# Channel attention: scores from stacked bf16 pieces, and four score banks

## The edit

Keys and values (the values already times the temperature) are each split by GpSimd into three bf16 pieces that add up to the float32 number. Each batch's pieces are stored to DRAM and loaded into two stacks of 72 partitions, on which every pair of pieces meets once; columns are ordered so that each head's 8 rows stand in the first partitions of its own slice. A head's scores are two bf16 matmuls over those 72 rows. The masked values and the copies of keys are gone. Score banks and buffers of exponentials are four instead of two, read-out follows three heads behind, the reciprocal two heads behind; the scaling of the queries moves from VectorE to GpSimd, which also splits batch b + 2, a step each four heads. Keys and values of a batch are evacuated in two instructions instead of four. All heads are written out with no loop.

```diff
+    PIECES = 3
+    STACK = PIECES * PIECES * DH
+    DEEP, LAG = 4, 3
...
+        piece_dram = nc.dram_tensor("h_piece_scratch", (B, 2 * PIECES, P, L), BF16, kind="Internal").ap()
...
-        head_mask = sb("head_mask", [P, H])
-        temp = sb("temp", [P, H])
+        b_v_temp = sb("b_v_temp", [P, D])
+        temp = sb("temp", [P, 1])
         xn = sb("xn", [P, TILES, D])
         norm = Norm(sb, sem, sb("squares", [P, TILES, D]))
         xn_t = sb("xn_t", [P, TOK])
         q_t = sb("q_t", [P, TILES, P])
-        k_all, v_all = sb("k_all", [P, TILES, D]), sb("v_all", [P, TILES, D])
-        k_b = sb("k_b", [P, 2, 2, D])
-        v_heads = sb("v_heads", [P, 2, H, L])
+        kv = sb("kv", [P, B, 2, L])
+        rest = sb("rest", [P, 2, L])
+        pieces = sb("pieces", [P, B, 2 * PIECES, L], BF16)
+        k_stack, v_stack = (sb(n, [STACK, 2, H, L], BF16) for n in ("k_stack", "v_stack"))
         q_heads = sb("q_heads", [P, 2, H, P])
-        e_b = sb("e_b", [P, 2, 2, L])
-        nmax, z_sum, z_inv = (sb(n, [P, 2, 2]) for n in ("nmax", "z_sum", "z_inv"))
+        e_b = sb("e_b", [P, DEEP, 2, L])
+        nmax, z_sum, z_inv = (sb(n, [P, DEEP, 2]) for n in ("nmax", "z_sum", "z_inv"))
         banks = ctx.enter_context(nc.psum_tensor("h_banks", [P, 8, BANK], F32))
-        s_bank = [banks[:, i, :].rearrange("p (a n) -> p a n", a=2) for i in range(2)]
-        y_bank = [banks[:, 2 + i, 0:L] for i in range(2)]
+        s_bank = [banks[:, i, :].rearrange("p (a n) -> p a n", a=2) for i in range(DEEP)]
+        y_bank = [banks[:, 4 + i, 0:L] for i in range(2)]
...
+            for b in range(B):
+                slot = b % 2
+                sp.wait_ge(split_done, b + 1)
+                sp.dma_start(piece_dram[b].rearrange("i p n -> p i n"), pieces[:, b, :, :]).then_inc(stored[b], 16)
+                sp.wait_ge(stored[b], 16)
+                after(sp, scored, (b - 1) * H)
+                rows = piece_dram[b].rearrange("i (d h) n -> (i d) (h n)", h=H)
+                for i in range(PIECES):
+                    sp.dma_start(v_stack[i * PIECES * DH:(i + 1) * PIECES * DH, slot, :, :].rearrange("p h n -> p (h n)"),
+                                 rows[PIECES * DH:2 * PIECES * DH, :]).then_inc(stacked[slot], 16)
+                    for j in range(PIECES):
+                        at = (i * PIECES + j) * DH
+                        sp.dma_start(k_stack[at:at + DH, slot, :, :].rearrange("p h n -> p (h n)"),
+                                     rows[i * DH:(i + 1) * DH, :]).then_inc(stacked[slot], 16)
 
         @block.gpsimd
         def _(pool):
+            chain = Chain(pool, pool_step)
             norm_rsqrt(nc, pool, norm)
+            pool.wait_ge(xnt_ready, 4)
             nc.gpsimd.memset(q_heads[:], 0.0).then_inc(q_zeroed, 1)
-            pool.wait_ge(loaded, 16 * len(LOADS))
-            nc.gpsimd.tensor_tensor(temp[:], temp[:], head_mask[:], ALU.mult).then_inc(temp_ready, 1)
-            pool.wait_ge(temp_ready, 1)
-
-            def body(b, slot):
-                if isinstance(b, int):
-                    pool.wait_ge(kv_ready, 2 if b == 0 else TILES)
-                after(pool, scored, b * H - H)
-                nc.gpsimd.tensor_copy(k_b[:, slot, :, :], k_all[:, bass.ds(2 * b, 2), :]).then_inc(staged, 1)
-                for g in range(4):
-                    nc.gpsimd.tensor_tensor(
-                        v_heads[:, slot, 4 * g:4 * g + 4, :],
-                        v_all[:, bass.ds(2 * b, 2), :].rearrange("p h d -> p (h d)").unsqueeze(1).to_broadcast([P, 4, L]),
-                        bcast(temp[:, 4 * g:4 * g + 4], L), ALU.mult).then_inc(staged, 1)
-
-            batches(nc.gpsimd, body)
...
+            pool.wait_ge(q_zeroed, 1)
+
+            def split(b, step):
+
+                part = pieces[:, b, :, :].rearrange("p (w i) n -> p w i n", i=PIECES)
+                if step == 0:
+                    pool.wait_ge(kv_ready, 2 * b + 2)
+                    chain.link(nc.gpsimd.tensor_copy(part[:, :, 0, :], kv[:, b, :, :]))
+                elif step == 1:
+                    chain.link(nc.gpsimd.tensor_tensor(rest[:], kv[:, b, :, :], part[:, :, 0, :], ALU.subtract))
+                elif step == 2:
+                    chain.link(nc.gpsimd.tensor_copy(part[:, :, 1, :], rest[:]))
+                else:
+                    nc.gpsimd.tensor_tensor(part[:, :, 2, :], rest[:], part[:, :, 1, :], ALU.subtract)\
+                        .then_inc(split_done, 1)
+                    pool.wait_ge(split_done, b + 1)
+
+            for b in range(2):
+                for step in range(4):
+                    split(b, step)
+            pool.wait_ge(q_ready, 4)
+            for n in range(HEADS):
+                b, m = n // H, n % H
+                pool.wait_ge(z_done, n + 1)
+                after(pool, out_done, n + 1 - H)
+                nc.gpsimd.tensor_tensor(q_heads[:, :, m, m * DH:(m + 1) * DH], q_t[:, 2 * b:2 * b + 2, m::H],
+                                        bcast(z_inv[:, n % DEEP, :], DH), ALU.mult).then_inc(q_scaled, 1)
+                if m % 4 == 3 and b + 2 < B:
+                    split(b + 2, m // 4)
...
 
-            def body(b, slot):
-                for n in range(H):
-                    act.wait_ge(max_done, b * H + (n + 1))
-                    after(act, out_done, b * H + (n - 1))
-                    for a in range(2):
-                        ins = nc.scalar.activation(e_b[:, n % 2, a, :], s_bank[n % 2][:, a, :], ACT.Exp,
-                                                   bias=nmax[:, n % 2, a:a + 1], accum_out=z_sum[:, n % 2, a:a + 1])
-                    ins.then_inc(exp_done, 1)
-
-            batches(nc.scalar, body)
+            for n in range(HEADS):
+                act.wait_ge(max_done, n + 1)
+                after(act, out_done, n + 1 - DEEP)
+                after(act, z_done, n + 1 - DEEP)
+                for a in range(2):
+                    ins = nc.scalar.activation(e_b[:, n % DEEP, a, :], s_bank[n % DEEP][:, a, :], ACT.Exp,
+                                               bias=nmax[:, n % DEEP, a:a + 1], accum_out=z_sum[:, n % DEEP, a:a + 1])
+                ins.then_inc(exp_done, 1)
 
         @block.vector
         def _(dve):
@@ -1804,86 +1825,91 @@
             dve.wait_ge(loaded, 16 * len(LOADS))
             for q in range(4):
                 dve.wait_ge(turned, q + 1)
-                nc.vector.tensor_copy(xn_t[:, q * BANK:(q + 1) * BANK], banks[:, q, :]).then_inc(xnt_ready, 1)
-            for t in range(TILES):
-                dve.wait_ge(kv_done, t + 1)
-                kv = banks[:, t % 4, 0:2 * D]
-                nc.vector.tensor_tensor(k_all[:, t, :], kv[:, 0:D], b_kv[:, 0:D], ALU.add)
-                nc.vector.tensor_tensor(v_all[:, t, :], kv[:, D:2 * D], b_kv[:, D:2 * D], ALU.add).then_inc(kv_ready, 1)
-            dve.wait_ge(q_ready, 4)
-            dve.wait_ge(q_zeroed, 1)
-
-            def scale(b, slot, m):
-
-                dve.wait_ge(exp_done, b * H + (m + 1))
-                after(dve, q_scaled, b * H + (m - 1))
-                nc.vector.reciprocal(z_inv[:, m % 2, :], z_sum[:, m % 2, :]).then_inc(z_done, 1)
-                dve.wait_ge(z_done, b * H + (m + 1))
-                after(dve, out_done, b * H + (m + 1 - H))
-                nc.vector.tensor_tensor(q_heads[:, :, m, m * DH:(m + 1) * DH],
-                                        q_t[:, bass.ds(2 * b, 2), m * DH:(m + 1) * DH],
-                                        bcast(z_inv[:, m % 2, :], DH), ALU.mult).then_inc(q_scaled, 1)
-
-            def add_y(b, slot):
+                nc.vector.tensor_copy(
+                    xn_t[:, q * BANK:(q + 1) * BANK].rearrange("p (t d h) -> p t h d", d=DH, h=H),
+                    banks[:, q, :].rearrange("p (t h d) -> p t h d", d=DH, h=H)).then_inc(xnt_ready, 1)
+            nc.vector.tensor_scalar(b_v_temp[:], b_kv[:, D:2 * D], temp[:, 0:1], None, ALU.mult).then_inc(bias_ready, 1)
+            dve.wait_ge(bias_ready, 1)
+            for b in range(B):
+                dve.wait_ge(kv_done, b + 1)
+                both = banks[:, b % 4, :].rearrange("p (a n) -> p a n", a=2)
+                nc.vector.tensor_tensor(kv[:, b, 0, :].rearrange("p (a n) -> p a n", a=2), both[:, :, 0:D],
+                                        b_kv[:, 0:D].unsqueeze(1).to_broadcast([P, 2, D]), ALU.add).then_inc(kv_ready, 1)
+                nc.vector.scalar_tensor_tensor(out=kv[:, b, 1, :].rearrange("p (a n) -> p a n", a=2), in0=both[:, :, D:2 * D],
+                                               scalar=temp[:, 0:1], in1=b_v_temp[:].unsqueeze(1).to_broadcast([P, 2, D]),
+                                               op0=ALU.mult, op1=ALU.add).then_inc(kv_ready, 1)
+            def add_y(b):
                 dve.wait_ge(out_done, b * H + H)
-                x_b = x_res[:, bass.ds(2 * b, 2), :]
-                nc.vector.tensor_tensor(x_b, x_b, y_bank[slot].rearrange("p (a n) -> p a n", a=2), ALU.add)\
```

(106 more changed lines are left out.)

## The computation

```python
x = x + _L1_attn_ref(_layernorm(x, axis=-1), Wq, bq, Wk, bk, Wv, bv, temperature)

q = (x @ Wq + bq).reshape(b, h, dh, t)      # h = 16, dh = 8, t = 256
k = (x @ Wk + bk).reshape(b, h, dh, t)
v = (x @ Wv + bv).reshape(b, h, dh, t)
attn = jnp.einsum('bhdt,bhds->bhts', k, v) * temperature
attn = jax.nn.softmax(attn, axis=-1)
out = jnp.einsum('bhdt,bhts->bhds', q, attn)
return out.reshape(b, t, d)
```

## The kernel as it stood

| what | value |
| --- | --- |
| median of the runs | 1987.69 us |
| profiled execution: time, span | 1988.91 us, 1987.1 us |
| mean granted TensorE clock, share of full | 0.938 |
| stage changed: projections and preparation | 1576.0 to 1593.4 us, TensorE busy 13.4 us, granted clock 0.77 |
| stage changed: head loop | 1593.4 to 1826.4 us |
| 1610.0 to 1826.4 us of it: busy | TensorE 211.2 us, VectorE 133.1, ScalarE 121.9, GpSimd 46.8 |
| the same stretch: granted clock | 1.00 |
| memset of `q_heads` on GpSimd | 3.51 us |
| product of 128x1024 for `v_heads` on GpSimd | mean 1.89 us |
| copy of 128x256 for `k_b` on GpSimd | mean 0.40 us |
| a load of 256 KB (`m_b_rows`), issue to landing | 3.1 us |
| a load of 3072 KB (`c_weights`), issue to landing | 12.3 us |

### One profiled run, no edit

The page is one execution under the profiler, slowest core; times in us unless marked ns, Lnnn a source line. Parts: engine busy times, 40 slices in busy tenths (PEclk is TensorE's granted clock), DMA queues, the critical chain, the costliest instruction groups (busy, mean ns, idle before and its releaser), DMA issues. The chain is left out here.

```text
span 1987.1 us, 34815 instructions
## 1 busy us (share of the span) xinstructions
PE 1702.3 (86%) x9248; PEld 1279.1 (64%) x9248; DVE 1405.1 (71%) x2527; ACT 1273.1 (64%) x3960; POOL 1099.7 (55%) x1108
## 2 busy tenths in 40 slices
PE   5699999989999997899999999888899499997824
PEld 2465565566556554588888888755688278886623
DVE  6899989999999997466666666724232566665377
ACT  4689989989998996377777777613122355555223
POOL 1289979988998995055555555704444343121014
PEclk9599999999999999999999999998899699999965
DMA  1123323333333333100000001003355200001000
GB/s 40 52 94 103 101 86 103 102 95 96 103 102 91 100 104 108 68 5 8 8 8 8 8 5 38 1 10 114 123 174 162 59 1 1 0 0 48 0 18 22
DMA packets 65605, 117.81 MB, mean 59 GB/s; under 512 B 9315, under 2 KB 25835, under 8 KB 65115
## 3 DMA queue, kind: packets, MB, share of 16 engines
q1 hardware_dynamic: 59896, 94.24, 15.7%
q0 software_dynamic: 5600, 22.30, 3.4%
HBM read 108.27 MB, written 11.15 MB: 60 GB/s over the span
## 5 line engine op out<-in xcount | busy, mean ns | idle before, releaser
L288 POOL TENSOR_TENSOR m_work<-m_du,m_b_rows 128x1024 f32<-128x1024 f32 x256 | 604.7, 2363 | 142.0 <-DVE m_work L511 70.3
L511 DVE TENSOR_TENSOR_SCAN m_work<-m_banks,m_work 128x1024 f32<-128x1024 f32 x256 | 582.6, 2276 | 3.2 <-ACT m_banks L374 2.8
L374 ACT ACTIVATE m_banks<-m_delta,m_a_neg 128x510 f32<-128x510 f32 x512 | 332.7, 683 | 33.0 <-DVE m_work L511 3.5
L616 PE MATMUL m_banks<-m_ident,m_work 128*128 128x128 f32 x2048 | 276.2, 279 | 72.3 <-DVE m_y_last L502 51.0
L616 PEld LDWEIGHTS m_banks<-m_ident,m_work 128*128 128x128 f32 x2048 | 224.3, 143 | 161.4 <-DVE m_work L511 112.0
L963 ACT ACTIVATE c_e_b<-c_banks,c_nmax 128x77 f32<-128x77 f32 (+2 forms) x768 | 242.8, 341 | 74.8 <-DVE c_nmax L1066 73.8
L625 PE MATMUL m_banks<-m_hc,m_ident 128*128 128x512 f32 x512 | 263.2, 596 | 0.4
L875 POOL TENSOR_TENSOR c_e_b<-c_e_b,c_z_inv 128x154 f32<-128x154 f32 (+2 forms) x384 | 169.4, 470 | 162.2 <-DVE c_z_inv L1075 160.3
L388 ACT ACTIVATE m_hc<-m_banks,m_c_cols 128x256 f32<-128x256 f32 x512 | 213.0, 468 | 0.9 <-PE m_banks L616 0.8
L1794 ACT ACTIVATE h_e_b<-h_banks,h_nmax 128x256 f32<-128x256 f32 x256 | 118.8, 469 | 106.4 <-PE h_banks L1868 98.9
L626 PEld LDWEIGHTS m_banks<-m_hc,m_ident 128*128 128x128 f32 x512 | 97.6, 191 | 122.9 <-issue 122.9
(11 more groups left out here) (394 smaller groups left out, 2930.1 us busy)
## 6 DMA issues: line engine op xcount, KB each, us to landing
m_b_rows<-m_b_scratch SPq DMA_DIRECT2D x256, 256.0 KB, 3.1
c_weights<-in_c_weights SPq DMA_DIRECT2D x1, 3072.0 KB, 12.3
e_x_sorted<-in_e_fill SPq DMA_DIRECT2D x1, 2838.0 KB
e_rows<-e_x_sorted SPq DMA_DIRECT2D x22, 129.0 KB, 2.2
e_y_back<-e_y_pairs SPq DMA_DIRECT2D x8, 256.0 KB, 4.9
c_weights<-in_c_band SPq DMA_DIRECT2D x1, 1771.0 KB
c_v_b<-c_v_ap_scratch SPq DMA_DIRECT2D x8, 140.0 KB
x_res<-in_x SPq DMA_DIRECT2D x1, 1024.0 KB, 5.5
```

The lines of the kernel that those rows point to most:

```text
L288: nc.gpsimd.tensor_tensor(bx[slot % 2].rearrange("p (k n) -> p k n", k=CT), du[:, :, cols], over_k(b_rows[:, slot, :]), ALU.mult).then_inc ...
L374: ins = nc.scalar.activation(time(decay[slot % 2])[:, 2 * k:2 * k + 2, 1:], time(delta[:, k, cols])[:, :, 1:], ACT.Exp, scale=a_neg[:, k, ...
L511: nc.vector.tensor_tensor_scan(state[slot], decay[slot], bx[slot], 0.0, ALU.mult, ALU.add)\
L616: ins = nc.tensor.transpose(turned_block(i)[:, k * P:(k + 1) * P], state[slot % 2][:, k * QUARTER + i * P:k * QUARTER + (i + 1) * P], iden ...
```

## On the chip

Run time went down by 2.9%.

The kernel after takes 1931.73 us (median of four runs, 1928.39 to 1934.02) against 1987.81 us of the kernel before measured beside it: a ratio of 0.9714, 95% interval 0.9697 to 0.9732. That is 56 us less. The profiled execution has a span of 1929.9 us at a mean granted clock of 0.937.

What follows compares the result with a forecast made beforehand. TensorE was taken to set the head loop's pace. At 1.26 us a head, 161 us plus some 4, the loop saves about 68; first scores come near 7 later; net 61 us less: 1927 us, range 1908 to 1952.

Steps and rivals of the forecast that it cites:

- TensorE's need: Head loop: with scores as two bf16 matmuls (0.21 us) and float32 read-out (0.86), TensorE needs 1.07 us a head, 137 for all.
- The pace above it: Head loop: read-out waits for scaled queries, their reciprocal behind the maximum of head n+2; 2.5 us for two heads, 1.26 each.
- GpSimd's splitting steps and the tail: Head loop: some 4 us added to the 161 us of the heads.
- The start: Before the head loop: first batch's keys and values must be split, stored and loaded; first scores near 7 us later.
- that load: Start of the stage: loading the first batch's 1.2 MB in twelve transfers takes about 6 us.
- The split of keys and values into pieces: Start of the stage: four GpSimd steps, about 3.6 us, behind a 3.5 us memset.
- the store: Start of the stage: storing the first batch's split keys and values takes about 3 us.
- Later batches: Head loop after the first batch: about 20 us are available for the same transfers, so they are hidden.
- The rival that was named: Head loop: TensorE granted half its clock, 2.14 us a head, 274 in all, kernel near 2035 us; slower given 0.05.

## Looking back

### Why the prediction was right, and which size was off

**The main cause.** The kernel is 56 us faster because TensorE, which was full in the head loop (busy for 211 of 216 us), lost three quarters of its time for the scores: 0.87 us a head as float32 matmuls, 0.22 us as two bf16 matmuls. With the whole change but the deeper buffers, the loop fell from 233.4 to 184.5 us and the kernel took 1945.9 us; with the buffers alone, scores in float32, the loop took 231.9 us and the kernel 1986.7 us (0.9983 of before, 0.9968 to 0.9997). With both the loop takes 167.5 us. A smaller part goes with the masked values: while GpSimd made them, VectorE's product for the scaled queries took 1.51 us instead of 0.17 and TensorE waited for it, some 8.5 us over the loop by the timeline. No run takes this alone off. It can't be the main part: 128 heads at float32's 1.73 us are 221 us, so all that is not TensorE's own work comes to 12 of the 65.9 us at most.

**TensorE's need.** The prediction put a head at 1.07 us of TensorE once the scores were bf16, 0.86 for the read-out and 0.21 for the scores. The trace after has 0.86 and 0.22, and with the read-out one head further behind heads came every 1.09 us inside a batch. The Trainium skill, FP8 and Floating Point Precision, section TensorE Precision Notes, counts a true float32 matmul as four passes; the trace agrees, 0.87 against 0.22 us for scores of the same columns.

**The pace above it.** The prediction said that the loop wouldn't reach 1.07 but about 1.26 us a head, since the reciprocal of a head stands behind the maximum of two heads later and the read-out waits for the queries scaled by it: 2.5 us for two heads. Measured are 2.55 us, with that wait at every second read-out (63 waits). With the read-out one head further behind, the wait was gone and heads came every 1.09 us inside a batch. This step holds. Its sum had a slip: the terms from the scores to the read-out (0.2, 0.69, 0.15, 0.25 and 0.2 us) add up to 1.49, not to the 1.45 it went on with; with 1.49 and TensorE's 1.07 it gives 2.56 us. On top it allowed some 4 us for GpSimd's splitting steps and the tail. The loop took 167.5 us against 165 predicted, 3.7 more than 128 heads of 1.28: about 3 are the tail (the last batch took 23.4 us, the others 20.3 to 21.3), and the first batch took up to 1 us longer than the rest, its first heads at half clock. The splitting steps cost nothing that the trace shows, so that the 4 us were right in size and only in part for the reason given.

**The start, where a size was off.** The prediction put the first scores 7 us later, with about 6 us for 1.2 MB in twelve transfers; they came 9.3 us later. The mis-sized term is that load: 13.8 us from the first issue to the first scores. The 6 us fit the two loads measured in the kernel before (256 KB landed in 3.1 us, 3072 KB in 12.3); here rows of 8 KB went to 72 partitions, 8 or 24 rows at a time. The split of keys and values into pieces (3.8 us against 3.6) and the store (2.8 against 3) were sized well; but the first load was issued 23.5 us after the stage's start, where the forecast (28.0 us of before, plus 7, less 6 for the load) puts it at 29. That hid 5.5 of the 7.8 us by which the load was undersized, and it was luck. The first keys and values were copied out of TensorE's banks from 15.6 us after the stage's start instead of 21.0, for two reasons that the prediction didn't name: they are now projected ahead of the queries, and the memset of GpSimd now waits until x is turned. In the kernel before one product of the normalization took 3.43 us instead of 0.34 while that memset ran; in the kernel after, all sixteen took 0.34 or 0.35. No run parts the two. The wait also let the granted clock fall from 1.00 to 0.50 ahead of the first heads, which the prediction hadn't counted; by the length of the first batch it cost up to 1 us.

**Later batches.** "Later batches have about 20 us for the same transfers, and are hidden" was true by luck rather than by margin. The prediction reckoned with about 6 us of loads, and they took 14.2. Splitting, store and loads end 20.7 us after a batch's start, and its sixteen heads take 20.5. TensorE waited 2.9 us for them in six batches. So the loop has two limits that lie together. With the read-out further behind alone, the kernel took 1928.3 us; with the later loads left out alone, 1929.3; with both, 1907.4 us, and TensorE was full again (a head every 1.08 or 1.09 us, but for the first few).

**The rival that was named.** Slower by a clock that falls since TensorE isn't always busy: the granted clock was 1.00 from the second batch to the end of the loop, with TensorE busy for 97.8 of 102 us from 1642 to 1744 us. In this loop it was lower only for the first heads, behind 11 us without work on TensorE. The loads of the first batch had made that gap, not a TensorE that was merely less busy.

In sum: 68 us were forecast from the loop and 65.9 came; 7 were to be given back at the start and 9.3 were; 61 forecast, 56 measured.

### What to carry to other kernels

Where TensorE is full and float32, count its passes first: pieces in bf16, stacked so that one pass takes them all, can cost a quarter. It needs a short contraction: a head has 8 rows here, so all nine pairs of pieces fit into 72 partitions. Deeper buffers were worth little until then (1.5 us of gain beside float32 scores, 17 beside bf16). When a stage gets faster, work out the next two limits and not only the next one: here an order of instructions and a chain of transfers stood within 0.2 us a batch of each other, and undoing either alone looked like no cause at all. A transfer that was far off the path is to be measured by rows and partitions like its own before it is called hidden.

### What the runs showed of the hardware

- A small product on VectorE with both inputs in SBUF took 1.51 us instead of 0.17 while GpSimd ran products of 128x1024 float32. The Trainium skill, SBUF — State Buffer, section SBUF: two separate sides, calls the port pair that the two share an exclusive lock, held for a whole instruction. The trace agrees: the product began at 1679.85 us and ended at 1681.36, about when GpSimd's first product of 1.89 us, begun at 1679.44, was over. In the kernel after, that product is on GpSimd (0.22 us), and VectorE's reciprocal stayed at 0.15 to 0.17 us beside GpSimd's splitting.
- A product of 128x128 float32 on VectorE, one of the sixteen of the normalization, took 3.43 us instead of 0.34 in the kernel before, beside GpSimd's memset of 128x4096 float32 (1573.96 to 1577.47 us). With the memset put behind them none took more than 0.35.
- Rows of 8 KB from DRAM took 0.78 us of an engine each in transfers of 8 and 24 rows, and 0.32 us each where transfers were cut over a leading dimension of three copies; 1.18 MB of them took 14.2 and 17.7 us. The Trainium skill, DMA: Bandwidth & Descriptors, section Rules for kernel authors, says that an outermost dimension smaller than 16, such as copies by broadcast, confines a transfer to at most that many engines. The trace agrees for the three copies: under three engines' worth of time was busy.
- With the read-out one head further behind, TensorE once waited 3.8 us for a batch's stacks. The granted clock fell from 1.00 to 0.58 over the next 4 us of heads and then was 1.00 again, so that this wait cost more than its own length.
